# Who issues the four transfers of the maxima's rows, and when the rows' places are worked out

## The diff under test

The row of maxima of a group is 4 x 512 long and shifted by 64 against the rows of `mrow`: 15 rows of each half go in one whole piece, and the last one wraps around and is cut in two. GpSimd keeps the two whole pieces. ScalarE, which copies `mrow`, waits for its own copy and issues the two wrapped pieces, which count on a semaphore of their own (`wrapped`). The second half of `place()` (from the product with the ranks on) becomes `places()`, and it and half of the clearing of the windows run behind the third of the short steps instead of the first. SyncE's and GpSimd's waits for `routed` move from in between the steps to the places where what they guard is used.

```diff
--- before.py
+++ after.py
@@ -475,6 +475,8 @@
                 if s.rb:
 
                     q = (s.qd + 2) % NQ
+                    if s.G == 0:
+                        sp.wait_ge(S("routed"), 1)
                     for half in range(2):
                         sp.wait_ge(S(f"bias_out{half}"), 16 * (s.G + 3))
                         n0, whole = half * HALF, HALF - 2
@@ -526,10 +528,7 @@
                     sp.wait_ge(S(f"xn_out{u}"), 16 * NB // 2)
                     sp.wait_ge(S(f"xT_out{u}"), 16 * NB // 2)
 
-            def tables_used():
-                sp.wait_ge(S("routed"), 1)
-
-            bodies(sp, emit, {1: rows_stored, 3: tables_used})
+            bodies(sp, emit, {1: rows_stored})
 
 
             sp.wait_ge(S("exp_done"), 16 * NQ * NB)
@@ -630,9 +629,6 @@
                     alone(pool)
                     pool.dma_start(line[r:r + 1, CLIP:QH * L - CLIP].rearrange("r (n l) -> r n l", l=P),
                                    mrow[r * HI:(r + 1) * HI - 1]).then_inc(S(f"mrow{s.p1q}"), 16)
-                for to, part in ((slice(QH * L - CLIP, QH * L), slice(0, CLIP)), (slice(0, CLIP), slice(CLIP, P))):
-                    alone(pool)
-                    pool.dma_start(line[:, to], mrow[HI - 1:2 * HI:HI, part]).then_inc(S(f"mrow{s.p1q}"), 16)
 
             def store_attention(s, fs):
                 for f in fs:
@@ -678,24 +674,26 @@
                 g.indirect_dma_start(xs[:, u], None, xn_d,
                                      bass.IndirectOffsetOnAxis(ap=order[:, n:n + 1], axis=0)).then_inc(S(f"xs_in{u}"), 16)
 
+            def scatter_ready():
+                pool.wait_ge(S("routed"), 1)
+                pool.wait_ge(S("order_zeroed"), 16)
+                for u in range(2):
+                    pool.wait_ge(S(f"xn_out{u}"), 16 * NB // 2)
+
             def spread_rows(s):
                 if s.b < 0 or s.after or s.last and s.qd >= 2:
                     return
                 if s.b == 0 and s.qd < 2:
                     return
+                if s.b == 0 and s.qd == 2:
+                    scatter_ready()
                 tiles = range(s.G - 2 + 2 * s.qd, s.G + 1 + 2 * s.qd) if s.last else [s.G - 2]
                 for t in tiles:
                     u, n = (t % 2, t // 2) if isinstance(t, int) else (s.qd % 2, 2 * s.b + s.qd // 2 - 1)
                     scatter(t, u, n)
 
-            def scatter_ready():
-                pool.wait_ge(S("routed"), 1)
-                pool.wait_ge(S("order_zeroed"), 16)
-                for u in range(2):
-                    pool.wait_ge(S(f"xn_out{u}"), 16 * NB // 2)
-
             assert NT == NQ * NB
-            bodies(pool, emit, {3: scatter_ready})
+            bodies(pool, emit)
 
 
             for n in range(XS, NBLK):
@@ -743,7 +741,8 @@
                 bank = ST[un % 2]
                 wait(pe, S("exp_done"), 16 * s.G + un - 1)
                 if un == 0:
-                    pe.wait_ge(S(f"mrow{s.qd}"), 64 * (s.b + 1))
+                    pe.wait_ge(S(f"mrow{s.qd}"), 32 * (s.b + 1))
+                    pe.wait_ge(S("wrapped"), 32 * (s.G + 1))
                 q, k = opsq[:, s.qd, h], opsk[:, s.qd]
                 J0 = J * P
                 n = h * TB + J
@@ -1136,8 +1135,14 @@
                             a.copy(o2T[:, k], PJ[k][:, :]).then_inc(S("o2_ev"), 1)
                     if s.p1 and un == TURN_MAX_AT:
                         act.wait_ge(S("max_turned"), s.G + 2)
-                        wait(act, S(f"mrow{s.qd}"), 64 * (s.b + 1))
+                        wait(act, S(f"mrow{s.qd}"), 32 * (s.b + 1))
+                        wait(act, S("wrapped"), 32 * (s.G + 1))
                         a.copy(mrow[:], FB[FILL_MAX % 3][0:2 * HI, 0:P]).then_inc(S("mrow_ev"), 1)
+
+                        act.wait_ge(S("mrow_ev"), s.G + 2)
+                        line = opsq[KROWS:KMAX, s.p1q].rearrange("r h l -> r (h l)")
+                        for to, part in ((slice(QH * L - CLIP, QH * L), slice(0, CLIP)), (slice(0, CLIP), slice(CLIP, P))):
+                            act.dma_start(line[:, to], mrow[HI - 1:2 * HI:HI, part]).then_inc(S("wrapped"), 16)
                     if s.T and un == OT_AT:
                         act.wait_ge(S("pv_done"), TB * s.G)
                         wait(act, S("o_turned"), s.G - 1)
@@ -1272,18 +1277,26 @@
                 v.memset(one_r, 1.0)
                 link(v.tensor_copy(blk0, iota_i.bitcast(I32)))
 
-            def finish_route():
-                place()
+            def clear_windows(quads):
+                first = HI - QH
+                for q in quads:
+                    v.memset(win[0:CLIP, q, first:HI, P:EPITCH], 0.0)
+                    ins = v.memset(win[CLIP:P, q, first:HI, 0:P], 0.0)
+                return ins
+
+            def start_route():
+                ranks_in_order()
                 dve.wait_ge(S("tri_done"), 1)
                 for u in range(2):
                     dve.wait_ge(S(f"xn_out{u}"), 16 * NB // 2)
                     dve.wait_ge(S(f"xT_out{u}"), 16 * NB // 2)
-                first = HI - QH
-                for q in range(NQ):
-                    v.memset(win[0:CLIP, q, first:HI, P:EPITCH], 0.0)
-                    v.memset(win[CLIP:P, q, first:HI, 0:P], 0.0)
-                ins = v.memset(arena[:, FAR_ZEROS:FAR_ZEROS + EPITCH], 0.0)
-                ins.then_inc(S("routed"), 1)
+                clear_windows(range(2))
+                link(v.memset(arena[:, FAR_ZEROS:FAR_ZEROS + EPITCH], 0.0))
+
+            def finish_route():
+
+                places()
+                clear_windows(range(2, NQ)).then_inc(S("routed"), 1)
                 dve.wait_ge(S("routed"), 1)
 
             def choose(c, part):
@@ -1334,7 +1347,7 @@
                     for k in range(2):
                         v.tensor_tensor(wts[:, k, tiles], m12[:, k, tiles], tmp, ALU.mult)
 
-            def place():
+            def ranks_in_order():
 
                 dve.wait_ge(S("ranks_mm"), 1)
                 half = NT // 2
@@ -1363,6 +1376,9 @@
                     ins = v.tensor_tensor(g1[:, tl], pos.rearrange("p e t -> p t e")[:, tl],
                                           ps[a][:, 0:half * NE].rearrange("p (t e) -> p t e", e=NE), ALU.add)
                 link(ins)
+
+            def places():
+                shift = P.bit_length() - 1
                 for k, oh in ((0, oh1), (1, oh2)):
                     link(v.tensor_tensor(oh, oh, g1, ALU.mult))
                     link(v.tensor_reduce(tmp64, oh, AX.X, ALU.add))
@@ -1497,7 +1513,7 @@
                             wait(dve, S(f"s_out{I % 2}"), 16 * (2 * (s.b - 1) + I // 2))
                             v.tensor_tensor(s_sb[:, I % 2], PJ[I % 2][:, 0:D], bo_bc[:], ALU.add).then_inc(S("op_ev"), 1)
 
-            bodies(dve, emit, {1: finish_route})
+            bodies(dve, emit, {1: start_route, 3: finish_route})
 
 
             def swiglu(n, u, pre=""):
```

## The program it belongs to

```python
xn = layernorm(x)                                  # x: 16 x 512 x 256, float32
# attention: 16 heads of 16, queries and keys of 512 rows
rel = clip(pos[None, :] - pos[:, None], -64, 64) + 64
scores = einsum('bhid,bhjd->bhij', qh, kh)
bias = take_along_axis(einsum('bhid,rd->bhir', qh, rel_pe), rel, axis=-1)
s = (softmax(scores + bias) @ vh, heads joined) @ out_w.T + out_b
# experts: each row goes to 2 of 16
router = sigmoid(xn @ gate_w + gate_b)
values, indices = top_k(router, k=2)               # values divided by their sum
ffn = xn + shared_mlp(xn) + sum over the two of value * expert_mlp(xn)
return x + s * silu(ffn)
```

## Where the time went without the edit

| what | value |
|---|---|
| time, median of 3 runs | 2121.7 us (2121.54 to 2127.74) |
| the profiled execution's own time | 2127.99 us |
| its span | 2126.3 us |
| TensorE matmul busy | 1842.9 us (87%) |
| VectorE busy | 1527.3 us (72%) |
| ScalarE busy | 907.5 us (43%) |
| GpSimd busy | 719.2 us (34%) |
| chain that ended last, by engine | TensorE 53%, VectorE 16%, DMA 11%, issue 11%, GpSimd 6% |
| of it, the transfers out of `mrow` | 5% |
| issue to landing, `mrow`'s transfers, median | 2.4 us (the whole pieces), 2.2 us (the wrapped ones) |

### Profiler output for the unedited kernel

How to read it: one execution, slowest core, us unless ns; L and a number is a source line. 1 busy time by engine, 2 the same in 40 slices (tenths; PEclk the granted TensorE clock), 3 DMA queues, 4 the chain that set the end, 5 groups by cost and what they waited for, 6 DMA issues and landing times.

```text
span 2126.3 us, 43124 instructions
## 1 busy us (share of the span) xinstructions
PE 1842.9 (87%) x13796; PEld 1185.5 (56%) x13796; DVE 1527.3 (72%) x4803; ACT 907.5 (43%) x1958; POOL 719.2 (34%) x1043
## 2 busy tenths in 40 slices
PE   4426999999999999998999999899999889998775
PEld 2313565555555555555556555555655577776554
DVE  6887788787887788787787878778786133333777
ACT  2202454444444444444444444444444434443333
POOL 2201223222332232233222223322223445554776
PEclk8756999999999999999999999999999999999999
DMA  9947898889888889888888898889886465666887
GB/s 308 348 124 193 223 249 237 224 240 248 246 241 232 242 225 251 238 241 238 232 228 243 240 249 235 232 232 247 238 233 183 123 184 175 188 181 155 247 257 218
DMA packets 504287, 482.05 MB, mean 227 GB/s; under 512 B 42146, under 2 KB 473586, under 8 KB 504066
## 3 DMA queue, kind: packets, MB, share of 16 engines
q1 hardware_dynamic: 447938, 408.02, 68.4%
q0 software_dynamic: 28448, 44.76, 8.4%
q10 hardware_dynamic: 27680, 26.52, 3.9%
HBM read 278.64 MB, written 199.89 MB: 225 GB/s over the span
## 4 chain that ended last, share of the span: by engine, by line
PE 53%; DVE 16%; DMA 11%; issue 11%; POOL 6%; SPq 1%; ACT 1%; POOLq 0%; DVEq 0%; ACTq 0%
PE bank L787 10%; PE bank L759 8%; PE bank L813 8%; PE bank L963 6%; DMA kept<-mrow 5%; PE bank L763 4%; DVE dump L1396 4%; POOL arena L715 3%; PE bank L974 3%; PE bank L845 3%; PE bank L762 3%; DVE columns L1417 3%; PE bank L836 3%; DMA arena<-expert_out,idx 2%; DVE bias_sb L1408 2%
## 5 line engine op out<-in xcount | busy, mean ns | idle before, releaser
L1125 ACT ACTIVATE kept<-bank 128x512 f32<-128x512 f32 x1024 | 607.2, 597 | 782.5 <-PE bank L763 770.1
L1396 DVE CUSTOM_DVE_ANT_1 dump<-bank,arena 128x512 bf16<-128x512 f32 x1024 | 664.3, 687 | 230.1 <-PE bank L787 173.6
L787 PE MATMUL bank<-kept 96*128 96x128 bf16 (+4 forms) x3072 | 371.0, 263 | 5.3 <-DVE mwin L1396 5.3
L759 PE MATMUL bank<-ident,arena 128*128 128x128 f32 x1536 | 353.5, 284 | 1.2 <-ACT kept L1125 0.9
L1408 DVE SCALAR_TENSOR_TENSOR bias_sb<-tri,bank 128x129 f32<-128x129 f32 x1024 | 286.1, 347 | 67.5 <-PE bank L802 66.2
L604 POOL TENSOR_TENSOR parts<-columns,parts 128x512 bf16<-128x512 f32 x96 | 111.6, 1163 | 611.1 <-DVE parts L1419 610.8
L759 PEld LDWEIGHTS bank<-ident,arena 128*128 128x128 f32 x1536 | 193.2, 142 | 206.5 <-ACT kept L1125 115.1
L787 PEld LDWEIGHTS bank<-kept 96*128 96x128 bf16 (+1 forms) x3072 | 196.9, 102 | 171.3 <-issue 112.8
L762 PE MATMUL bank<-kept 98*128 98x64 bf16 (+3 forms) x1024 | 282.0, 275 | 0.0
L763 PE MATMUL bank<-kept 98*128 98x448 bf16 (+3 forms) x1024 | 281.4, 275 | 0.0
L813 PE MATMUL bank<-kept,vals 128*17 128x512 f32 x2048 | 277.3, 614 | 0.7 <-ACT kept L1125 0.7
(11 more groups left out here) (146 smaller groups left out, 2536.4 us busy)
## 6 DMA issues: line engine op xcount, KB each, us to landing
arena<-bias_rows SPq DMA_DIRECT2D x128, 768.0 KB, 9.1
kept<-qk_parts SPq DMA_DIRECT2D x192, 384.0 KB, 7.6
bias_rows<-bias_sb SPq DMA_DIRECT2D x128, 516.0 KB
qk_parts<-parts SPq DMA_DIRECT2D x96, 384.0 KB
qk_parts<-parts SPq DMA_DIRECT2D x96, 256.0 KB
expert_out<-arena SPq DMA_DIRECT2D x144, 128.0 KB
arena<-bias_rows SPq DMA_DIRECT2D x256, 64.0 KB, 8.8
qk_parts<-parts SPq DMA_DIRECT2D x96, 128.0 KB
```

Source lines behind the costliest of these rows:

```text
L759: pe.matmul(bank[:, c0:c0 + P], rows, one, is_transpose=True, start=i == 0, stop=True, skip_group_check=i > 0)
L787: mm = pe.matmul(bank[to, c0:c0 + m], q[:, h, rows], k[:, X, h, j0:j0 + m], start=True, stop=True)
L1125: a.activation(probs[:, J % 2, h], ST[un % 2][:, :], ACT.Exp).then_inc(S("exp_done"), 1)
L1396: v.tensor_tensor_reduce(dump[:, un % 2].rearrange("p (a c) -> p a c", a=2), FB[un % 3][:, :].rearrange("p (a c) -> p a c", a=2), near_and ...
```

## Expected

VectorE was taken to bound the start, and TensorE's waits for GpSimd's four transfers the step ends. The sum was 2121.7 - 7 (start) - 8 (step ends) = 2106.7 us, stated as 2107 us, range 2094 to 2121 us.

## Measured

Run time went down by 2.5%.

The kernel after takes 2072.14 us in the median of four runs (2063.03 to 2081.67), against 2124.66 us (2121.54 to 2127.74, four runs) of the kernel before timed beside it. The ratio is 0.9746, with a 95% interval of 0.9714 to 0.9777: 2.5% faster, some 54 us.

The account below looks back on a forecast made before the run.

Parts of the forecast that it names:

- The start: 7 us for the filled gap: At the start, places and half the clearing move into VectorE's idle 7.22 us behind the first maxima's biases, saving 7 us.
- GpSimd's part complete 1.04 us earlier: At each of 64 step ends, ScalarE issues the last two transfers (0.518 us each), so GpSimd's part completes 1.04 us earlier.
- At most 31 us; ... I count a quarter, 8 us: Shorter TensorE waits at step ends: at most 31 us over 30 waits; 8 us counted, VectorE's biases often the next limit.
- ScalarE's issues free of charge: ScalarE's two issues of about 0.37 us and one wait, some 0.9 us a step, fit between exponentials: no charge.
- The strongest way to the other side: ScalarE's transfers land late beside SyncE's full queue; 31 steps wait 2 us more, giving 2177 us; chance of slower 0.10.

## Afterwards

### Why the prediction was right on the direction and wrong on the size

The measured cause of the gain is that the last of a group's maxima reach the queries' rows earlier, because GpSimd issues two transfers a step and not four. With this alone the kernel took 2075.8 us, a ratio of 0.9795 to the kernel before (0.9751 to 0.9839), and with the routing's half alone 2118.97 us, a ratio of 0.9988 (0.9961 to 1.0016). With ScalarE issuing the two wrapped pieces but two spare transfers put in front of GpSimd's own, it took 2123.94 us, 0.9978 (0.9944 to 1.0012): the loss is back. In the traces TensorE's waits put down to these transfers fell from 45.0 to 4.6 us, and its idle time in front of the `swap` transposes, the first of which opens a step, from 45.7 to 7.8 us. The forecast was 2107 us, in a range of 2094 to 2121 us; the kernel took 2072.14 us.

**The start: 7 us for the filled gap.** VectorE's idle 7.22 us were filled with the places, the next maxima began 7.4 us earlier, and by the fourth group the kernel was 7.3 us ahead. But the gain was counted as one of its own beside that of the transfers, and it is not. With the transfers' half alone this gap shrank to 2.52 us and the kernel was 10.1 us ahead by the fourth group. The two halves draw on the same idle time. In its times the routing alone can't be told from nothing, and what it adds to the other half (0.9746 against 0.9795, with intervals that overlap) can't either.

**GpSimd's part complete 1.04 us earlier.** It held: the time from the start of ScalarE's copy to GpSimd's last issue went from 3.32 to 2.29 us.

**"At most 31 us; ... I count a quarter, 8 us."** This is the term that failed, twice over: it measured some 43 us (0.0205 of 2121.7 us, with the transfers moved alone). The quarter came from the thought that VectorE, often still at its biases when the step turns, would be the next limit. It was often still at work: it was busy for 28.3 of the 45.7 us of TensorE's waits. But it was not the limit, since it ran out of work before the next maxima behind 31 of the 32 waits, and then stood idle for 43.3 us in sum. That idle time could be given back: VectorE's idle time in front of the maxima fell by 46.4 us (230.1 to 183.7) when TensorE's waits fell by 40.4 us. The bound was no bound either. Taking at most 1.04 us from each wait of before gives 27 us, yet the waits fell by 40.4 us; a wait of 3.2 us vanished too. In the traces GpSimd's last piece landed 5.69 us behind the copy's start before and 4.21 us after, in the mean of the steps. Of these 1.48 us, 1.08 us are the earlier last issue; the other 0.40 us are a shorter way from the last issue to the landing (2.35 and 1.95 us). For the pieces that ScalarE issues after the change no landing is shown.

How the gain divides between the issuing time and the number of transfers in GpSimd's queue stays open. With GpSimd held by one subtraction and a wait, and still two transfers in its queue, the kernel took 2098.47 us, ratio 0.9878 (0.9819 to 0.9937), where the two spare transfers cost the whole gain. But the subtraction held GpSimd as long as two issues in the median only. In 21 of the 64 steps it was shorter by 0.3 to 2.5 us, and 13.1 of the 18.0 us by which TensorE's idle times at the openings differ between the two kernels lie in these steps. Nor does the number of transfers alone settle how late they land: GpSimd's two whole pieces took up to 7.1 us with the two spare ones in front of them, up to 4.7 us behind one subtraction, and up to 7.8 us behind three, with no transfer added.

The Trainium skill, "DMA: Bandwidth & Descriptors", section "Issuing engines are not separate DMA queues", says that all transfers run on the same 16 DMA engines and that issuing from several engines saves only the issuing time, which is usually small relative to the transfer. Here an issue of 0.52 us is small against a landing of 2.3 us, but two of them stood on TensorE's path at the turn of the steps, and moving them made the kernel 2.05% faster. The trace has 1.08 of 1.48 us as issuing time; for the other 0.40 us, the shorter landing, no run shows a cause. The same page of the Trainium skill, section "Why a DMA increments its semaphore by 16 and not by 1", states that a transfer from GpSimd is complete when all 16 DMA engines have reported, and one from ScalarE or SyncE when those that it uses have. That would make a GpSimd transfer of 0.2 KB as late as the busiest of 16 engines; no run here shows it.

**The clock was not in the sum.** Behind some of the long waits TensorE ran at half speed for a while. In the kernel before, it waited 3.20 us until 1006.31 us. Its windows there (after the length, busy us of TensorE, its weight loads, VectorE, ScalarE and GpSimd, each with its number of instructions; then the granted clock, the DMA engines' share and GB/s):

```profile
1001.00:1006.30 5.30, 1.24 (x13) 0.76 (x12) 3.16 (x12) 1.19 (x2) 3.59 (x8) 0.75 0.55 177
1006.30:1011.00 4.70, 4.69 (x25) 2.19 (x26) 1.31 (x4) 1.19 (x2) 3.30 (x6) 0.55 0.99 246
1011.00:1014.00 3.00, 3.00 (x32) 2.26 (x31) 2.62 (x8) 2.27 (x4) 1.10 (x2) 1.00 0.99 259
```

It worked without a break from 1006.3 to 1011 us, but a transpose of 128x128 took 0.42 us there and 0.27 us from 1011 us on. The mean of 0.55 is nearly all the lower of the two levels, 1.2 GHz, and 1.00 is 2.4 GHz. At 0.55 the stretch of 4.7 us lost about 2.1 us (an estimate, 0.45 of 4.7), so that wait cost 5.3 us and not 3.2. Behind such a wait six steps of before opened at the low clock and two of after, and TensorE's busy time fell by 7.4 us with the same instructions. The waits do not decide it alone: three more steps of after opened with a transpose of 0.48 us and no wait in front, and with GpSimd held by one subtraction there were 26 waits, 31.2 us in all, only two low openings and a higher mean clock (0.965) than after the change (0.960). Idle time at the step starts (37.9 us less) and busy time (7.4 us less) make 45.3 of the 46.4 us between the spans; other waits moved both ways, for the biases from 61.0 to 45.2 us, for the maxima from 5.3 to 17.3 us. The Trainium skill, "TensorE: Matmul & The Clock Gate", section "What's actually happening", names these two levels and says that activity releases the gate; the two rows agree.

**ScalarE's issues free of charge.** Nearly right, though each takes 0.571 us and not 0.37: TensorE's waits that the profile puts down to exponentials, at the line of the `swap` transposes, were 1.6 us and became 4.9 us.

**The strongest way to the other side**, late landings of ScalarE's pieces beside SyncE's full queue, did not come: two waits of 4.6 us in all were left for both engines' pieces.

### What to carry to other kernels

When an engine that bounds the kernel waits for a transfer, don't ask whether the engine that may be the next limit is busy in the same stretch. Ask whether it runs out of work behind the wait. Here VectorE was busy in most of the waits, and yet most of their time could be given back. Before adding up two gains, look whether both draw on the same idle time: here the faster transfers closed two thirds of the gap that the moved work was to fill. A chain of small transfers in front of such a wait is worth cutting over two issuing engines, and the gain can exceed the issuing time. And an experiment that holds an engine up for a given time is to be checked step by step: a hold that agrees in the median was too short in a third of the steps, and most of the difference lay there.

### What the runs showed of the hardware that was not expected

- Two extra transfers of 0.2 KB in GpSimd's queue, which nobody on TensorE waits for, cost the whole gain of the change (0.9978 against 0.9746), with the other pieces landing at up to 7.1 us instead of 4.4. How much of it is their issuing time was not isolated.
- GpSimd, when it already stood waiting for ScalarE's copy, began a subtraction 0.32 us behind the copy's start, and the issue of a transfer 0.84 to 0.90 us behind it (medians of three runs). From the subtraction's end to an issue that waits for it 0.60 us passed.
- Holding GpSimd up by a further 0.8 us a step beyond the kernel before (three subtractions) cost 5.1%, 109 us or 1.7 us a step: idle time and half clock add up.
- ScalarE takes 0.571 us to issue a transfer of 0.2 KB, and 0.366 us for one of 512 KB. No run tells why.
- GpSimd's issue stood still for 2.06 us with no releaser that the profile shows, ahead of 1001.75 us of the kernel before: 5.87 us from the copy's start to the last issue, where 3.32 us is usual. The same step did so in all four kernels with four GpSimd transfers a step (5.84 to 5.88 us) and in none with two. Another step, with its copy at 1348.0 us, did so in both kinds (5.89 us before, 4.89 us after). The wait of 3.20 us above is the first of these; its cause is open.
